# Swapping an image turn and an expert product between two slots of a software pipeline

## The diff under test

The first turn of a mixed image goes from slot 60 of its finish step to slot 0 of the next step. The sixteenth expert product goes the other way: the expert products of blocks 6 and 7 now stand in slots 60 to 63 (they were in 61, 62, 63 and in slot 0 of the next step). On GpSimd the eighth mixing chain moves from the head of the next step to the end of the finish step, behind the seventh; its place in GpSimd's order stays the same. The last image keeps its first turn in slot 60, and the final step has only the second turn.

```diff
 def schedule():
-    jobs = [(0, "tail", "expert", 7, 1)]
+    jobs = [(0, "tail", "image", 0, 0)]
     jobs += [(1 + n, "finish", "combine", 1, n) for n in range(2)]
     jobs += [(4 + n, "conv", "conv", 0, n) for n in range(8)]
     jobs += [(3, "tail", "image", 1, 0)]
...
     jobs += [(at, "finish", "expert", n // 2, n % 2)
-             for n, at in enumerate((43, 44, 47, 48, 50, 53, 54, 55, 56, 57, 58, 59, 61, 62, 63))]
+             for n, at in enumerate((43, 44, 47, 48, 50, 53, 54, 55, 56, 57, 58, 59, 60, 61, 62, 63))]
     jobs += [(51 + n, "attend", "combine", 0, n) for n in range(2)]
-    jobs += [(60, "finish", "image", 0, 0)]
     return sorted(jobs, key=lambda job: job[0])
...
 LAST_JOBS = sorted([(16,) + job[1:] if job[2:4] == ("hidden", 1) else job for job in JOBS], key=lambda job: job[0])
+LAST_JOBS = sorted(LAST_JOBS + [(60, "finish", "image", 0, 0)], key=lambda job: job[0])
+FINAL_JOBS = [job for job in JOBS if job[2:4] != ("image", 0)]
...
-    for group, stage, kind, i, j in LAST_JOBS if "last" in stages else JOBS:
+    for group, stage, kind, i, j in LAST_JOBS if "last" in stages else FINAL_JOBS if stages == ("tail",) else JOBS:
...
-                if "tail" in stages:
-                    mix(step + OFFSET["tail"], base, where, 7)
                 if "last" in stages:
                     layer_rstd(1, finish, 1)
...
                 if "finish" in stages:
                     mix(finish, base, where, 6)
+                    mix(finish, base, where, 7)
                 pool.sem_clear(pool_step)
```

## The program it belongs to

```python
x = x + _L0_conv_ref(_gn(x), L0_conv_weight, L0_conv_bias)
t = _to_tokens(x)                                # 1024 tokens of 128 channels per image
t = t + _L1_attn_ref(_ln_t(t), ...)              # 16 heads of 8, softmax, combine, feed-forward
t = t + _L1_ffn_ref(_ln_t(t), ...)               # the experts:
...
router_probs = jax.nn.softmax(x @ router_w + router_b, axis=-1)
top_p, top_i = jax.lax.top_k(router_probs, K)    # K = 2
top_p = top_p / jnp.sum(top_p, axis=-1, keepdims=True)
expert_out = jnp.einsum('bnd,edc->bnec', x, expert_w) + expert_b
gathered = jnp.take_along_axis(expert_out, top_i[..., None], axis=2)
return jnp.einsum('bnk,bnkc->bnc', top_p, gathered)
...
x = _from_tokens(t, x)                           # turned back to channels x pixels
```

## Baseline

| | |
|---|---|
| time, median of 3 runs | 4207.96 us (4207.21 to 4208.48) |
| profiled execution | 4209.23 us, span 4207.3 us |
| TensorE (PE) busy | 4001.1 us, 95% |
| ScalarE (ACT) busy | 3872.8 us, 92% |
| VectorE (DVE) busy | 3239.3 us, 77% |
| GpSimd (POOL) busy | 1789.1 us, 43% |
| chain of waits | PE 73%, ACT 18%, DVE 4%, POOL 3% |
| granted TensorE clock, mean | 0.987 |

### Its profile

How to read it: one execution, slowest core, us unless ns; L and a number is a source line. 1 busy time by engine, 2 the same in 40 slices (tenths; PEclk the granted TensorE clock), 3 DMA queues, 4 the chain that set the end, 5 groups by cost and what they waited for, 6 DMA issues and landing times.

```text
span 4207.3 us, 108023 instructions
## 1 busy us (share of the span) xinstructions
PE 4001.1 (95%) x45828; PEld 1346.4 (32%) x45828; DVE 3239.3 (77%) x7811; ACT 3872.8 (92%) x4129; POOL 1789.1 (43%) x2042
## 2 busy tenths in 40 slices
PE   3899999999999999999999999999999999999985
PEld 1233333333333333333333333333333333333222
DVE  7468778778778777878777878778878877877756
ACT  0999999999999999999999999999999999999991
POOL 1125454345454335454335444335444334444324
PEclk7999999999999999999999999999999999999997
DMA  2101111111111101111111111111111111111100
GB/s 69 44 23 41 52 51 37 52 31 37 51 52 37 51 31 37 52 51 37 51 32 36 52 51 42 47 34 39 47 51 43 45 36 37 47 51 42 37 17 11
DMA packets 82339, 177.07 MB, mean 42 GB/s; under 512 B 6288, under 2 KB 7640, under 8 KB 81856
## 3 DMA queue, kind: packets, MB, share of 16 engines
q1 hardware_dynamic: 79568, 169.24, 12.4%
q10 hardware_dynamic: 2288, 0.92, 0.1%
HBM read 86.18 MB, written 83.89 MB: 40 GB/s over the span
## 4 chain that ended last, share of the span: by engine, by line
PE 73%; ACT 18%; DVE 4%; POOL 3%; issue 1%; DMA 0%; SPq 0%; DVEq 0%; POOLq 0%
PE sums_acc L488 35%; ACT probs L659 18%; PE bank L499 13%; PE scores L468 12%; PE bank L523 8%; PE bank L541 3%; POOL hidden L716 1%; PE bank L547 1%; POOL hidden L717 1%; DVE hidden L1147 1%; DVE context_t L1076 0%; DVE sums L1059 0%; DVE context L1068 0%; POOL hidden L718 0%; PE bank L581 0%
## 5 line engine op out<-in xcount | busy, mean ns | idle before, releaser
L659 ACT ACTIVATE probs<-scores 128x1024 f32<-128x1024 f32 x4096 | 3871.0, 1050 | 232.0 <-PE scores L468 214.4
L488 PE MATMUL sums_acc<-probs,values 128*32 128x512 f32 x16384 | 2137.2, 604 | 0.9 <-DVE sums L1059 0.6
L468 PE MATMUL scores<-queries,keys 32*128 32x512 f16 x8192 | 808.4, 385 | 83.4 <-ACT probs L659 82.3
L716 POOL TENSOR_TENSOR hidden<-hidden 128x512 f32<-128x512 f32 x253 | 346.3, 1369 | 851.8 <-DVE x L1134 694.6
L684 POOL TENSOR_TENSOR variance<-token_stats,eps 128x4 f32<-128x4 f32 x256 | 92.4, 361 | 1032.4 <-DVE token_stats L898 1032.4
L488 PEld LDWEIGHTS sums_acc<-probs,values 128*32 128x32 f32 x16384 | 346.4, 108 | 551.0 <-issue 525.1
L468 PEld LDWEIGHTS scores<-queries,keys 32*128 32x128 f16 x8192 | 205.7, 91 | 937.9 <-ACT probs L659 604.4
L1147 DVE TENSOR_TENSOR hidden<-bank,gates_unscaled 128x512 f32<-128x512 f32 x497 | 342.0, 688 | 180.6 <-PE bank L499 179.5
L523 PE MATMUL bank<-padded,w_conv 128*128 128x512 f16 x1674 | 414.8, 387 | 17.5 <-DVE padded L889 17.5
L499 PE MATMUL bank<-w_expert,normed 128*32 128x512 f16 x5988 | 416.6, 380 | 3.9 <-DVE x L1139 1.7
L499 PEld LDWEIGHTS bank<-w_expert,normed 128*32 128x32 f16 x5988 | 169.3, 96 | 365.2 <-DVE hidden L1147 152.5
(11 more groups left out here) (215 smaller groups left out, 3978.9 us busy)
## 6 DMA issues: line engine op xcount, KB each, us to landing
key_rows<-turned SPq DMA_DIRECT2D x128, 256.0 KB
query_rows<-turned SPq DMA_DIRECT2D x128, 256.0 KB
keys<-key_rows SPq DMA_DIRECT2D x128, 256.0 KB
queries<-query_rows SPq DMA_DIRECT2D x128, 256.0 KB
image<-in_x SPq DMA_DIRECT2D x32, 512.0 KB, 3.5
out_image<-image_out SPq DMA_DIRECT2D x32, 512.0 KB, 3.0
sums<-in_conv_w SPq DMA_DIRECT2D x1, 576.0 KB, 5.4
probs<-in_expert_w SPq DMA_DIRECT2D x1, 512.0 KB, 7.9
```

What stands on the lines that cost most here:

```text
L468: last = nc.tensor.matmul(scores[pair % 3][:, head % 2 * HALF:(head % 2 + 1) * HALF], keys[rows, quad, 128 * blk:128 * (blk + 1)], queries ...
L488: last = nc.tensor.matmul(sums_acc[STRIP * head:STRIP * (head + 1), :], values[:, blk, 8 * (quad // 2) + 2 * head + quad % 2, :], probs[:, ...
L659: nc.scalar.activation(probs[:, at % RING, :], scores[at % 3][:, :], ACT.Exp, scale=SCORE_SCALE).then_inc(probs_ready, 1)
L716: link(nc.gpsimd.tensor_tensor(pair[:, 0, :], pair[:, 0, :], pair[:, 1, :], ALU.add))
```

## Forecast, written ahead of the run

TensorE was taken to set the pace (73% of the chain of waits). Swap about nothing, second turn's wait 30 times 0.22 us = 6.6 us, cut to 5.5 us, last image within 1 us either way: 4202.5 us, range 4196 to 4209.

## Measured

About level: a run takes 0.28% more time than it did.

The changed kernel takes 4219.3 us, median of 10 runs (4218.12 to 4220.32), against 4208.09 us before in the same comparison: a ratio of 1.0028, with a 95% interval of 1.0019 to 1.0036. It is slower by 11.2 us. The profiled execution took 4220.32 us, with a span of 4218.4 us. Busy times have hardly moved: TensorE 4000.2 us, ScalarE 3871.0 us, VectorE 3228.2 us, GpSimd 1794.1 us; the granted clock is 0.988. TensorE has no more work than before, so the 11 us are waiting. Between the stores of the second and the thirtieth image to be stored, 28 steps apart, the traces give 3529.9 us after and 3519.2 us before: 10.7 us more, or 0.38 us for each step. Nearly all of the loss is in the steady step.

A forecast was written before the change was run, and what follows sets the result against it.

The forecast's parts named there:

- the swap of slots: On TensorE, slot 60 grows 0.06 us and slot 0 shrinks about as much; by itself worth about nothing.
- the wait of the second turn for the chain: In slot 3 TensorE waits 0.22 us per image for GpSimd's last mixing chain; starting some 0.5 us earlier removes it.
- The step that failed: Copy of second turn and conv split on VectorE may pass on less before the first conv product: 6.6 becomes 5.5 us.
- a gain of 6.6 us: The second turn's vanished wait on TensorE, 30 images times 0.22 us, before anything is taken off.
- The rival that was priced: Slot 1's combining product waits 0.3 us for the first turn's copy, 30 steps: about 4217 us; slower by over 0.2%: 0.10.
- The gain itself: Whole kernel: 5.5 us less from the second turn's vanished wait, giving 4202.5 us.

## Looking back

### Why the prediction was wrong

The prediction was 4202.5 us (4196 to 4209) with a chance of 0.10 for slower; measured were 4219.3 us, slower by 11.2 us.

**The main cause.** The change lets GpSimd start its last mixing chain 0.6 us earlier within the step, and all that GpSimd does next comes earlier too. Its next-but-one work, the x1 bias addition (a bias added to normalised tokens), thereby starts 0.11 us before an instruction of VectorE instead of 0.64 us after its start. That instruction is the split: the second of two that write the image for the convolution as two fp16 parts. It now ends 1.08 us behind the addition's end and takes 2.26 us instead of 1.65 us. The copy of the second turn stands behind the split on VectorE, and it alone frees the single PSUM bank for the first conv product, which now waits 0.57 us in each step (5.7 us in ten). This was shown from two sides. With the chain made late again, and the swap of slots kept, the split took 1.65 us and the kernel 4206.44 us, level with the 4207.95 us of before within the uncertainty. With the chain early and the addition alone put behind the split, the split took 1.20 us, the conv product waited for nothing, and the kernel took 4202.55 us.

**That the swap of slots is worth nothing** was right. In the traces the slot with the expert product instead of the turn grew from 1.91 to 1.97 us, and slot 0 shrank from 2.00 to 1.94 us. The swap without the earlier chain took 4206.44 us against 4207.95 us before, a ratio of 0.9996 with an interval of 0.9986 to 1.0005.

**That the wait of the second turn for the chain would vanish** was right: 2.2 us in ten steps before, none after. The slot with that turn went from 2.17 us (1993.13 to 1995.30) to 1.90 us (1998.81 to 2000.71).

**The step that failed** is the deduction that was to cover the copy and the split on VectorE. They "end just before the first conv product needs them and may pass on less", said the prediction, and took 1.1 us off a gain of 6.6 us. It saw the place, but its sum left the split as long as before, 1.65 us, so that the split could at most eat up a part of the gain. What GpSimd does behind the earlier chain stood in the sum at nothing. The split's length depended on what GpSimd did beside it, and when GpSimd did it was just what the change moved: the split became 0.6 us longer in each step. The first conv slot went from 1.98 us (1997.48 to 1999.46) to 2.60 us (2002.90 to 2005.50), 0.62 us more; less the 0.27 us of the turn's slot that is 0.35 us for each step, near the 0.38 us that the steps lost.

The trace of before could have told it. The bias addition that started within the split took 2.14 us, against 1.3 us elsewhere. The split itself took 1.65 us in the steady steps, but only 1.20 to 1.23 us for the first four images, while the pipeline fills; beside the first of them GpSimd did nothing. The first split of the kernel before, from its timeline, and all 32 of them (ns, min/median/max):

```profile
25.25 1.23 DVE L889 SCALAR_TENSOR_TENSOR padded<-layer,padded 128x1024 f16<-128x1024 f32 x1
...
L889 DVE SCALAR_TENSOR_TENSOR padded<-layer,padded x32: 1195/1652/1660, 25.2 to 3757.1; 128x1024 f16<-128x1024 f32 x32
```

Two instructions that both stretch where they overlap are a warning that their order matters.

**The rival that was priced**, the combining product behind the first turn's copy in slot 0 (4217 us), did not come about; that its time lay close to the measured one was chance. The copy ended at 1996.19 us and the combining product started at 1996.49, 1.20 us behind the start of its slot's score products, as before the change. The kernel that keeps this order with the chain late shows no loss (4206.44 us).

**The gain itself** was sized well: with the addition kept off the split the kernel came to 4202.55 us, a ratio to before of 0.9986 with an interval of 0.9976 to 0.9996. That this is the predicted time to 0.1 us is luck, since the interval is some 8 us wide. Nor does it test the 1.1 us taken off: there the split took 1.20 us, less than the 1.65 us of before, and with 1.65 us how much of the gain would have passed on was not run. The change as it was made had a second consequence that took this gain and more.

### What to carry to other kernels

Before an off-path engine is let go earlier, list what it will run next and beside what on VectorE, and price each pair in the other order. Here an addition of GpSimd, 1.28 us long, that started 0.11 us ahead of an instruction on VectorE's path made that one 1.05 us longer than alone. Durations that differ between equal instructions in one trace hint at pairs that hold each other. Look beyond the steady steps for the shortest: the split of before took 1.65 us in every one of them, and 1.20 us only while the pipeline filled. Where the gain is real, one wait that keeps the off-path instruction behind the critical one can save it: here it turned 4219.3 us into 4202.55 us.

### What the runs showed of the hardware

In the pairs that follow, an instruction of VectorE and one of GpSimd overlapped, and the one that started second became longer by most of the time of the overlap. GpSimd's spans are rough in the profile, so hundredths of a us should not be leant on. The second part of the conv split (the split above), with two inputs in SBUF, took 1.20 us with nothing of GpSimd beside it, 1.65 us when it started 0.57 us before the end of a GpSimd multiplication, and 2.25 us when it started 1.17 us before the end of a GpSimd addition; in the last two it lasted 1.08 us beyond that end. The other way round, a GpSimd addition over 128 x 4 elements, of 0.20 us in the median, took 1.18 us when it started 1.12 us before the split's end. An instruction with a single tensor as input was held too: the image's normalisation (L884) took 0.79 us in the kernel before and 1.40 us after, where it started at 1996.11 us, within the first addition of the mixing chain, which ran to 1996.96 us.

The Trainium skill, page "SBUF — State Buffer", section "Who interferes with whom", states the rule: VectorE and GpSimd share a port pair as an exclusive lock, for which a VectorE instruction in a two-port mode contends, and one with two SBUF inputs against a GpSimd instruction that reads SBUF. In the same section it says, "Issue order, not op shape, decides who blocks." The traces agree: with the order of the split and the addition turned round, it was 2.25 us for the split instead of 1.65 us, and 1.28 us for the addition instead of 2.14 us. Whether the normalisation ran in a two-port mode, no run here shows.
